# Vision transformer layer on one core: streaming the probabilities through four column tiles

**Profiler page.** How to read it: one execution, slowest core, us unless ns; L and a number is a source line. 1 busy time by engine, 2 the same in 40 slices (tenths; PEclk the granted TensorE clock), 3 DMA queues, 4 the chain that set the end, 5 groups by cost and what they waited for, 6 DMA issues and landing times.

```text
span 334.4 us, 11326 instructions
## 1 busy us (share of the span) xinstructions
PE 283.7 (85%) x4854; PEld 199.1 (60%) x4854; DVE 201.1 (60%) x549; ACT 172.0 (51%) x310; POOL 70.5 (21%) x78
## 2 busy tenths in 40 slices
PE   4296999999788578595999999999876899998883
PEld 2176766877557467474788887886755453333331
DVE  1445087967477569788465466575587362465571
ACT  2445363342523156853566885666654565445731
POOL 8001114201103131132178322352200030000000
PEclk9787999999969879789599999999999899559999
DMA  8999960000000000000000000000000000010102
GB/s 226 284 297 269 251 159 2 5 3 4 0 2 2 5 2 2 2 2 2 4 3 4 4 4 2 2 6 2 4 2 0 2 1 2 1 25 2 25 0 50
DMA packets 16848, 13.88 MB, mean 42 GB/s; under 512 B 4128, under 2 KB 16416, under 8 KB 16800
## 3 DMA queue, kind: packets, MB, share of 16 engines
q1 hardware_dynamic: 16800, 13.18, 15.9%
HBM read 12.34 MB, written 0.84 MB: 39 GB/s over the span
## 4 chain that ended last, share of the span: by engine, by line
PE 63%; DVE 17%; ACT 8%; issue 7%; SPq 2%; DMA 2%; POOL 0%; ACTq 0%; DVEq 0%; POOLq 0%
PE banks L1149 10%; PE banks L1424 8%; PE banks L1408 6%; PE banks L1435 5%; PE banks L1449 4%; PE banks L1548 3%; PE banks L1583 3%; PE banks L1532 2%; PE banks L1569 2%; PE banks L1239 2%; DMA pixels<-in_x_dram 2%; PE banks L1155 2%; DVE pixels L918 2%; PE banks L1169 1%; PE banks L1209 1%
## 5 line engine op out<-in xcount | busy, mean ns | idle before, releaser
L1424 PE MATMUL banks<-pixels,convw 64*64 64x204 f32 x768 | 43.4, 358 | 9.9 <-DVE pixels L922 9.9
L309 POOL TENSOR_TENSOR qbd<-q,weights 128x448 f32<-128x448 f32 x32 | 31.4, 984 | 89.6 <-PE banks L1408 89.4
L1149 PE MATMUL banks<-pixels,taps 64*64 64x204 f32 x800 | 40.7, 355 | 9.2 <-DVE pixels L226 6.3
L1149 PEld LDWEIGHTS banks<-pixels,taps 64*64 64x64 f32 x800 | 32.3, 142 | 15.3 <-DVE pixels L226 7.0
L918 DVE TENSOR_REDUCE pixels<-banks 128x8 f32<-128x408 f32 x32 | 18.6, 583 | 35.9 <-PE banks L1424 33.8
L1424 PEld LDWEIGHTS banks<-pixels,convw 64*64 64x64 f32 x768 | 30.1, 143 | 14.5 <-issue 11.4
L1408 PE MATMUL banks<-kbd,qbd 64*64 64x102 f32 x1024 | 33.0, 270 | 2.9 <-issue 1.5
L1408 PEld LDWEIGHTS banks<-kbd,qbd 64*64 64x64 f32 x1024 | 26.3, 144 | 7.6 <-issue 4.3
L284 POOL TENSOR_TENSOR rstd<-var_eps,minus_half 102x8 f32<-102x8 f32 x8 | 13.1, 1639 | 77.2 <-DVE var_eps L710 77.1
L523 ACT ACTIVATE pixels<-banks 128x816 f32<-128x816 f32 x32 | 27.2, 851 | 0.0
L1449 PEld LDWEIGHTS banks<-vbd,pixels 115*51 115x51 f32 x512 | 15.7, 133 | 18.1 <-issue 13.5
(11 more groups left out here) (175 smaller groups left out, 505.0 us busy)
## 6 DMA issues: line engine op xcount, KB each, us to landing
pixels<-in_x_dram SPq DMA_DIRECT2D x16, 434.0 KB, 6.8
pixels<-in_x_dram SPq DMA_DIRECT2D x32, 108.5 KB, 6.9
out_dram<-pixels SPq DMA_DIRECT2D x8, 102.0 KB
weights<-in_w_dram SPq DMA_DIRECT2D x1, 652.0 KB, 8.8
weights<-in_w_dram SPq DMA_DIRECT2D x1, 564.0 KB, 7.8
taps<-in_w_dram SPq DMA_DIRECT2D x1, 416.0 KB, 3.5
```

The costliest lines, as they stand in the source:

```text
L309: pool.tensor_tensor(qbd[u][:, :].rearrange("p (c h i) -> p c h i", c=QB, h=H), qv.unsqueeze(2).to_broadcast([128, QB, H, NI]), w("headmas ...
L1149: last = nc.tensor.matmul(bank[r][64 * s:64 * s + 64, 0:2 * EN], tap(u, r), src, start=(u == 0), stop=(u == PW - 1))
L1424: last = nc.tensor.matmul(bank[2 + r][64 * to:64 * to + 64, 0:4 * N], convw[64 * r:64 * r + 64, k * HI:(k + 1) * HI], src[64 * r:64 * r + ...
```

**Timings so far.**

- runs: 334.08, 334.38, 338.35 us; median 334.38 us
- profiled execution: 336.93 us, span 334.4 us, mean granted PE clock 0.911
- busy: PE, its weight loads, DVE, ACT, POOL: 283.7, 199.1, 201.1, 172.0, 70.5 us
- chain of work that ended last: PE 63%, DVE 17%, ACT 8% of the span

**Task.**

```python
h = gelu(unfold(x) @ weight + bias)                   # 64 x 51 x 64
# attention on layernorm(h), 8 heads of 8 channels
q, k, v = split(x @ w_qkv.T + b_qkv)
qgr, _ = qr(q); kgr, _ = qr(k)
a = concat([q@k.T * s0, (q@k.T)**2 * s1, (qgr@kgr.T)**2 * s2])   # 24 maps of 51 x 51
a = conv_w @ batchnorm(a) + conv_b                    # 24 maps to 8
a = softmax(a, axis=-1)
out = (a @ v).transpose(0, 2, 1, 3).reshape(b, n, c)
h = h + out @ w_proj.T + b_proj
# expert layer on layernorm(h): router, best 2 of 6 experts of three layers each
h = h + combined
```

**Patch.**

- `values` swaps the operands: 32 columns of values of one head (8 of each sequence and 16 zeros) are stationary on one of four column tiles of 32, and the head's 51 probability columns are streamed. Heads 2t and 2t+1 add up in tile t, so one pass of four products is followed by another. The result has channels on partitions: row 32t + 16i + 8g + d for head 2t + i, sequence g, channel d.
- The denominators come from the same 8 products with a stationary tile of ones, into columns 64 to 114 of bank 5, once for each of the 128 rows.
- DVE takes the reciprocal of all 128x51 denominators and does one 128x51 product straight into `normed`. The turning on PE, the activation on ACT and their semaphores go.
- The rows have another order than the projection weights, so POOL makes a permutation matrix in step 10 and PE permutes the weights once, between steps 17 and 18; a second product carries the value bias through the projection, and ACT copies both.
- `VBD` has 8,192 columns, where it had 4,608; POOL clears them all at the start. POOL no longer writes ones into it, nor clears the two `heads` tiles.
- The pipeline ends one step earlier on PE and two on ACT; the last half steps' `hidden_first(0)` and `hidden_second(0)` come after it.

```diff
@@ DVE
-            def normalise(s, u, wait):
+            def normalise(s, u):
                 dve.wait_ge(S["av_s"], s + 1)
-                if wait:
-                    dve.wait_ge(S["ot_s"], s)
...
-                nc.vector.reciprocal(rv, o[:, :, :, D]).then_inc(S["rsum_s"], 1)
+                nc.vector.reciprocal(rsum[u], bank[5][:, 64:64 + N]).then_inc(S["rsum_s"], 1)
                 dve.wait_ge(S["rsum_s"], s + 1)
-                for k in range(2):
-                    r = slice(64 * k, 64 * k + N)
-                    nc.vector.tensor_tensor(on[u][r, :].rearrange("p (g k h d) -> p g k h d", g=2, k=2, d=D)[:, :, k],
-                                            o[r, :, :, 0:D], rv[r].unsqueeze(3).to_broadcast([N, 2, H // 2, D]),
-                                            ALU.mult).then_inc(S["on_s"], 1)
+                nc.vector.tensor_tensor(n_sb[:, ds(s * N, N)], bank[5][:, 0:N], rsum[u], ALU.mult).then_inc(S["on_s"], 1)
@@ PE
             def values(s, u, wait):
                 pe.wait_ge(S["pt_s"], s + 1)
                 if wait:
-                    pe.wait_ge(S["on_s"], 2 * s)
-                if s >= 2:
-                    pe.wait_ge(S["o_done"], s - 1)
-                V9 = 2 * (D + 1)
-                for j in range(H // 2):
-                    for k in range(2):
-                        h = k * (H // 2) + j
-                        last = nc.tensor.matmul(bank[5][64 * k:64 * k + N, j * V9:(j + 1) * V9],
-                                                pts[u][0:64 + N, h * QM:h * QM + N],
-                                                VBD[0:64 + N, ds(s * (H * V9) + h * V9, V9)], start=True, stop=True)
+                    pe.wait_ge(S["on_s"], s)
+                for k in range(2):
+                    for i in range(2):
+                        for t in range(H // 2):
+                            h = 2 * t + i
+                            src = VBD[0:64 + N, ds(s * VW + 32 * h - 16 * i, 32)] if k == 0 else ones[0:64 + N, 16 * i:16 * i + 32]
+                            last = nc.tensor.matmul(bank[5][32 * t:32 * t + 32, 64 * k:64 * k + N], src, pts[u][0:64 + N, h * QM:h * QM + N],
+                                                    start=(i == 0), stop=(i == 1))
                 last.then_inc(S["av_s"], 1)
 
-            def out_transposes(s, u, wait):
...
+            def projection_weights():
+
+                pe.wait_ge(S["perm_done"], 1)
+                nc.tensor.matmul(bank[6][:, 0:128], perm[:, :], w("wproj"), start=True, stop=True)
+                nc.tensor.matmul(bank[6][:, 128:129], w("wproj"), vec("bv"), start=True, stop=True).then_inc(S["wproj_mm"], 1)
...
             def project(b):
-                pe.wait_ge(S["o_done"], (b + 1) * BP)
+                pe.wait_ge(S["on_s"], (b + 1) * BP)
+                pe.wait_ge(S["wproj_done"], 2)
@@ ACT
-            def heads_out(s):
-                act.wait_ge(S["ot_s"], s + 1)
-                if s + 1 < PAIRS:
-                    act.wait_ge(S["on_s"], 2 * s + 4)
-                nc.scalar.activation(n_sb[:, ds(s * N, N)], bank[5][:, 256:256 + N], ACT.Identity,
-                                     bias=vec("bv")).then_inc(S["o_done"], 1)
...
+            def projection_weights():
+
+                act.wait_ge(S["wproj_mm"], 1)
+                nc.scalar.activation(wproj[:, :], bank[6][:, 0:128], ACT.Copy).then_inc(S["wproj_done"], 1)
+                nc.scalar.activation(bproj[:, :], bank[6][:, 128:129], ACT.Identity, bias=vec("bproj")).then_inc(S["wproj_done"], 1)
@@ POOL
+                elif s == 10:
+                    pool.tensor_copy(perm[:, :].rearrange("p (h g d) -> p g h d", h=H, g=2),
+                                     ident.rearrange("p (g h d) -> p g h d", g=2, h=H)).then_inc(S["perm_done"], 1)
```

More of the change, by code:

```diff
@@ L45 @@
 TT = 2 * N
+VW = H * 4 * D
 T2 = PAIRS // 2
@@ L127, in vit_tower_kernel @@
         qbd = [sb(f"qbd{u}", [128, QB * HI]) for u in range(2)]
-        on = [sb(f"heads{u}", [128, 128]) for u in range(2)]
+        ones = sb("ones", [128, 3 * 2 * D])
+        perm = sb("perm", [128, 128])
+        wproj = sb("wproj_heads", [128, 128])
+        bproj = sb("bproj_values", [128, 1])
         pr = [sb(f"probs{u}", [128, NC4 * 128]) for u in range(2)]
@@ L176, in vit_tower_kernel @@
         rmaxc = [part(1, 8) for _ in range(2)]
-        rsum = [part(1, 16) for _ in range(2)]
+        rsum = [part(1, N) for _ in range(2)]
         rh = part(1, 2 * GN)
@@ L192, in vit_tower_kernel @@
             mstep z_mm ik_cp sel_cp z_cp bd_done kp_mm kp_done cvec_mm cvec
-            qbd_ready dots sq3 mix rmax_s rmaxc_s sub_s exp_s tr_s pt_s av_s rsum_s on_s ot_s o_done
-            proj_mm h_attn xc2_done sq2_done cen2_mm var2_mm eps2_s pow2_s bc2_mm xn2_done
+            qbd_ready dots sq3 mix rmax_s rmaxc_s sub_s exp_s tr_s pt_s av_s rsum_s on_s
+            perm_done wproj_mm wproj_done proj_mm h_attn xc2_done sq2_done cen2_mm var2_mm eps2_s pow2_s bc2_mm xn2_done
             rh_mm rh_done lg_mm lg_done lt_mm route route_exp wt_mm wt_done
@@ L268, in _ @@
                 pool.memset(pr[u][:, :], 0.0).then_inc(S["pads"], 1)
-                pool.memset(on[u][:, :], 0.0).then_inc(S["pads"], 1)
             pool.memset(q_sb[:, COLS:COLS + 8], 0.0).then_inc(S["pads"], 1)
-            pool.wait_ge(S["pads"], 5)
+            pool.memset(ones[:, :], 0.0).then_inc(S["pads"], 1)
+            pool.wait_ge(S["pads"], 4)
             for half in range(2):
-                pool.wait_ge(S["zero_vbd"], 1 + half)
-                pool.memset(vbd[64 * half:64 * half + N, :, :, half, D:D + 1], 1.0).then_inc(S["zero_vbd"], 1)
-            pool.wait_ge(S["zero_vbd"], 3)
+                pool.memset(ones[64 * half:64 * half + 64, :].rearrange("p (k g d) -> p k g d", k=3, g=2)[:, 0:3:2, half], 1.0)\
+                    .then_inc(S["pads"], 1)
+                pool.wait_ge(S["pads"], 5 + half)
+            pool.wait_ge(S["zero_vbd"], 1)
             pool.wait_ge(S["half_s"], 1)
@@ L446, in value_tokens @@
             def value_tokens(g):
-                act.wait_ge(S["zero_vbd"], 3)
+                act.wait_ge(S["zero_vbd"], 1)
                 act.wait_ge(S["v_mm"], g + 1)
@@ L636, in _ @@
             swap_halves()
+            projection_weights()
             steady(step, 18, 20)
-            for s in range(20, PAIRS + 5):
+            for s in range(20, PAIRS + 3):
                 step(s, s % 2)
@@ L652, in _ @@
                     weights_out(0)
[L653 to L656, removed]
+            hidden_first(0)
+            hidden_second(0)
             hidden_first(1)
@@ L946, in step @@
                 if steady or 3 <= s < PAIRS + 3:
[L947 removed]
+                    normalise(s - 3, 1 - u)
             def hidden_second(m):
@@ L1607, in _ @@
             pe.wait_ge(S["kp_done"], 4)
-            steady(step, 16, 20)
+            steady(step, 16, 18)
+            projection_weights()
+            steady(step, 18, 20)
             after = {20: project, 21: center2, 22: variance2, 24: broadcast2, 26: router_hidden, 27: router_logits, 28: router_transposes,
                      32: route_weights}
-            for s in range(20, PAIRS + 4):
+            for s in range(20, PAIRS + 3):
                 step(s, s % 2)
```

21 lines of the change are left out of this document (5 added, 16 removed).

**Outcome.** New time over old: 0.970, so faster.

In the first comparison the changed kernel took 327.26 us (median of 6 runs, 321.60 to 331.42), the kernel before 336.85 (6 runs, 334.08 to 339.91), with a ratio of 0.970, 95% interval 0.961 to 0.979. Four later comparisons gave 0.985 (0.980 to 0.991), 0.980 (0.974 to 0.986), 0.983 (0.974 to 0.992) and 0.986 (0.977 to 0.994). These ratios leave out the slow runs, those over 1.5% above the fastest of their kernel, and put the gain at 5 to 10 us; by the medians of all runs it is 7.9 to 9.6 us in each comparison. So the changed kernel is faster in all five, but more than 2% faster beyond doubt only in the first. All runs together, without one execution of 1,318.61 us, told of at the end: 328.27 us (27 runs) against 336.53 (58 runs), **about 8 us**. The forecast was 327.7. The profiled execution took 327.55 us (span 325.7, mean granted clock 0.920).

The account below looks back on a forecast made before the run. PE bounds the pipeline's middle, with a 3.00 us ring of mixing and row maximum next. 1.6 + 2.0 + 0.5 + 1.2 + 1.8 - 0.45 = 6.7 us off the 334.38 median gives 327.7 us, range 322.5 to 333.

Parts of the forecast that it names:

- tail: End of the attention pipeline up to the second projection: 1.8 us gained in all.
- values block: PE block of each attention step: 32 instructions at 13.2 ns, 0.42 us where it was 0.49.
- The spacing rival: New values instructions keep about 32.3 ns each, block 1.03 us: 6.3 us slower, 340.7 us; chance 0.05.
- Ring of 3.00 us: Mixing and row maximum share one pair of PSUM banks, so no step turns in under 3.00 us.
- The rival by which it would take 3.18: DVE's small operations beside POOL's stretch the step to today's 3.18 us: 1.6 us less gain, 329.3 us; chance 0.13.
- bare steps: Nine of 18 mid-pipeline periods, without an extra PE block: 0.18 us gained each, 1.6 us.
- steps with one more block: Nine of 18 mid-pipeline periods with an extra PE block, bound by PE: 0.22 us gained each, 2.0 us.
- the wait at 211.60: PE stood 0.49 us for ACT's activation before the values block; its removal gains 0.5 us.
- Early steps: 111 to 168 us, DVE sets the pace; removed waits and two PE-bound steps gain 1.2 us.
- 240 to 257 us: DVE's routing chain sets the pace and its division costs the same: 0 gained.
- the middle piece: Near the pipeline's end, one turning at half clock before layer 1 goes: 0.15 us gained.
- "The clock falls": Less PE work, longer idling, half clock from 240 to 255 us: about 3 us lost, 330.7 us; chance 0.17.

Follow-up runs that it names:

- hop, turning or both back: Changed kernel with the ScalarE activation, one PE turning product a step, or both put back: medians 331.70, 331.78 and 334.51 us.
- the kernel without ones: Changed kernel without the eight products with ones, denominators missing, the reciprocal reading the values instead: median 320.77 us (3 runs).

**Why the prediction was right, point by point.**

The time was right by two errors that cancel, which is luck. The gain is 336.53 - 328.27 = 8.3 us by all runs, not 6.7; and the median of three runs that it was taken from, 334.38, lies 2.2 us below the 336.53 of 58. Within the gain, too, a tail forecast too small and a values block forecast too short offset each other in part. The second projection came not 6.7 but 10.6 us earlier in the first pair of traces, of which the part behind it gave back 1.9.

- **Values block: mis-sized.** The price of an instruction was right, 12.5 ns for 13.2. What was missed is the fixed 0.1 us before the transposes, which the old block of 0.49 us may have held as well (not tried). So a block that was to be 0.07 us shorter is 0.50. The step wins 3.18 - 3.02 = 0.16, all of it the turning. The spacing rival falls: 20 ns was its condition. The 25 ns of the Trainium skill, "TensorE: Matmul & The Clock Gate", section "Back-to-back issue gap", disagree with the 12.5 ns that these products take on four column tiles in this trace.
- **Ring of 3.00 us: right, but not reached**, since PE's step is 3.02; with less on PE it appeared at 3.01. The rival by which it would take 3.18 falls.
- **Steps 10 to 29.** From the first to the last mixing of the 18 periods the traces have 164.99 to 232.06, 67.07 us, so 2.89 less. By single periods: bare steps 1.17 (forecast 1.6), steps with one more block 1.57 (2.0), the wait at 211.60 0.5 (0.5), projection weights -0.35 (-0.45). Both misses are the values block's.
- **Early steps: right, as far as the traces can tell.** Forecast 1.2 us, by the wait at the values of step 5 and DVE's 0.87 behind it. The first pair of traces differs by 53.50 - 47.80 = 5.70 from the first dots to step 10, but the repeats show that as one execution's: from step 5 to 10 the kernel before took 30.12 and 26.95, with hop, turning or both back it is 26.2 to 27.3, the changed kernel 25.5 to 25.9. The wait of 3.56 us for the activation went, but 1.11 us for the keys and 1.29 for the exponentials came in its place, both of ACT, so that the sign "no wait of PE for an ACT activation at about 137" did not come. Against the kernels with something put back 0.3 to 1.8 us belong to the change; against the two traces of the kernel before it would be 1.1 to 4.6.
- **240 to 257 us: forecast 0, lost 0.3** (13.29 for 13.01). Ahead of the mixing of step 30 PE now waits 1.54 us for DVE's subtraction, where it was 0.85: what PE saves turns into that wait.
- **Tail: half of it missed.** The forecast had 1.8 us in three pieces. The values of pair 30 were to start 0.45 us earlier behind the last mixing, and it was 5.73 - 5.23 = 0.50. The turning before layer 1 was to save 0.15 us, but from those values to the second layer it was 4.82 - 3.10 = 1.72. From the second layer to the projection it was to be 1.2, and it was 3.07 - 1.53 = 1.54. Together 13.62 - 9.86 = 3.76, and the changed kernel repeats its 9.86 within 0.01 us. So the step that failed is the middle piece: the forecast let the half clock behind the wait for the activation stand and took one turning out of it. In every trace with the activation the clock fell there; with the change it stayed at 1.00, so the whole piece ran faster (before and after, columns as in the earlier trace rows):

```profile
258.00:262.00 4.00, 4.00 (x46) 2.65 (x45) 0.65 (x3) 1.14 (x3) 0.00 (x0) 0.57 0.00 0
```

```profile
250.00:254.00 4.00, 2.85 (x80) 1.79 (x84) 1.78 (x6) 2.09 (x4) 0.00 (x0) 1.00 0.00 0
```

Part was given back in the first pair: from the projection on the changed kernel lost 70.49 - 68.63 = 1.86 us, with half clock from 263.4 to 266.8 and from 277 to 294 us, where the kernel before has only the one long stretch from 285.3 to 302.4. Over the traces that last part took 67.25 and 68.63 us before, 66.34 to 70.73 after, so what is given back on average stays open.
- **Division, POOL's clearing: right.** 0.47 and 0.21 us; clearing took 6.92 us, under the same cover.
- **"The clock falls" did not decide**, though one of its signs came: half clock from 154.2 to 157.6 us, behind a wait of PE; from 240 to 255 it stayed at 1.00.

**What to carry to other kernels.**

Cost a block from its start to the start of the next one, in that place: the change to another tile shape belongs to it, and shorter instructions don't take it away. A hop through a second engine costs its waits and what the clock does behind them, not its busy time: ACT's one copy a step cost 3.4 to 4.3 us at the end of the pipeline, where PE waited for it. Before an effect of a few microseconds is put down to a change, take a second trace of each kernel: one stage of the kernel before differed by 3.2 us between its own two traces.

**What was not expected of the hardware.**

Most of the half-clock stretches shown above came behind waits of PE of 1.3 to 3.6 us, but not all. In the changed kernel's first trace PE was busy throughout from 258 to 262 us, its last wait had been 0.16 us at 257.38, and at 263.4 the clock fell all the same:

```profile
258.00:262.00 4.00, 4.00 (x28) 2.04 (x24) 2.45 (x6) 3.56 (x6) 0.00 (x0) 1.00 0.00 0
262.00:266.00 4.00, 4.00 (x25) 1.68 (x24) 1.49 (x4) 1.76 (x5) 3.27 (x2) 0.67 0.01 4
```

Such a stretch begins about 8 us behind the second projection in all four traces of the changed kernel, and in none of the two of the kernel before; why there, stays open. Nor did a busy PE bring the clock back soon: from 277 to 294 us it was busy 16.96 of 17 us at half clock. By the places of these stretches the part behind the second projection took 66.34 to 70.73 us in four traces of one kernel.

One execution of the changed kernel took 1,318.61 us and one of the kernel without ones 484.82, both listed with a granted clock of 1.00. The page of the long one, and of the first trace of the same kernel, on one line (busy us, mean ns):

```profile
L1420 PE MATMUL banks<-pixels,convw 64*64 64x204 f32 x768 | 214.3, 1395 | 0.0
```

```profile
L1420 PE MATMUL banks<-pixels,convw 64*64 64x204 f32 x768 | 41.7, 347 | 10.8 <-DVE pixels L926 10.8
```

A product of TensorE took four times as long. The other engines did not slow down: DVE's subtraction takes 643 ns on average in both traces. The page of the long execution has no row of the granted clock, which the pages of all other traces have, so the 1.00 may mean only that no change of the clock was recorded. The other 27 runs of the changed kernel show nothing of it; its cause was not looked for.
